# A bound of the logits taken from the weights in place of the data's norms, and index score tiles divided four and four over a batch

## The chip, the cores and the metric

The kernel runs on one core of one Trainium2 chip. The metric is the time on the device of one execution, in microseconds (us). Five engines work side by side, each with its own queue of instructions: TensorE (PE; its weight loads are listed as PEld), VectorE (DVE), ScalarE (ACT), GpSimd (POOL) and SyncE (SP), which here issues nearly all DMAs. They meet through semaphores.

## The reference

One transformer layer on x of shape (4, 1024, 128), with 16 heads of 8 channels. Beside the attention stands an index: it scores every earlier row, the 64 best rows of each row are kept, and all others are hidden from the softmax.

```python
# x: layer norm of the input; B, S, D = 4, 1024, 128
Q, K, V = heads of x @ qkv_w.T;  Q, K = _rope(Q), _rope(K)
iq = (x @ iq_w.T).reshape(B, S, 4, 64);  ik = x @ ik_w.T;  iw = x @ iw_w.T
dots = jnp.einsum('bthd,bsd->bths', iq, ik)
index_scores = jnp.sum(jax.nn.relu(dots) * iw[..., None], axis=2)
_, top_idx = jax.lax.top_k(jnp.where(causal, -1e9, index_scores), 64)
bias = 0 where a row is in top_idx, -1e30 elsewhere
logits = jnp.einsum('bhtd,bhsd->bhts', Q, K) / sqrt(8) + bias
out = jnp.einsum('bhts,bhsd->bhtd', softmax(logits), V) @ wo_w.T
# x + out, then x + ffn(layer norm): 128 -> 512, gelu, 512 -> 128
```

## The kernel before

It has three phases, one after the other, with a barrier between them.

**Projection phase** (`project_and_select_first`). The eight half batches n of 512 rows go through a software pipeline of rounds m = 0 to 8. In round m PE projects the index operands and values of half batch m (`index_phase`), turns the next normalised rows (`turn`), and projects queries and keys of half batch m - 1 (`head_phase`, each plain and with swapped channels for the rope). DVE multiplies by cosine and sine (`rope`), POOL adds (`rotate`), ACT and POOL split the result into three bf16 parts (`high`, `middle`, `low`), and SP stores them. `fill(m, q)` places the work of batch 0's index between these steps: PE makes score tiles (`dots`), ACT applies relu and the weights, POOL sums, and DVE selects.

A score tile (a "chunk" in the code, `CHUNKS`) is 128 rows by up to 512 columns for two of the four index heads; a batch has 24, in the order of its eight row tiles (row tile i has 2 chunks per 512 columns begun). Selection takes row tiles in pairs p = 0 to 3: eight rounds r of MAX8 and MATCH_REPLACE8 on each, and then L356, which writes what is hidden. Its cost rises with the columns, so pair 3 is the longest.

The bound: softmax subtracts from the logits one number that is at least as large as each. Before, it comes from the data: ACT squares the rotated queries and keys (`square`), PE sums the squares per head (`norms`), DVE keeps the running maximum (`take_peaks`), and after the last half batch two turns on PE, reductions on DVE and a root on POOL give one number. If the scaled bound is above SAFE = 40, each engine takes a second program with exact row maxima; otherwise the first.

**Attention phase** (`attend_all`), four batches b of 48 steps k each, in the order head group, half of the rows, key tile (`STEPS`). In a step PE makes the logits of step k + 1 (L1053, L1057), weighs values with the probabilities of step k (L1073, `weigh`), ACT computes the exponentials (L1171). Twelve steps are one head group hg. Beside batch b runs the index of a later batch: `chunks_of(b, k)` says which score tiles PE makes after step k (L269), ACT takes the relu (L280) and POOL combines them (L323 to L328, `combine`). ACT has a buffer of two score tiles and waits until POOL is done with the one two before. DVE selects for batch b + 1 (`select`), in an order set against the steps (`EVENTS`). In batch 0 stand all 24 score tiles of batch 1 and the first ("AHEAD") of batch 2; in batch b > 0 the rest ("BEHIND") of batch b + 1 and the AHEAD of batch b + 2. The last batch has none. SP loads the queries and keys of a head group after the logits two groups before it are made (`load_head_group`, 12 DMAs), and the index operands `idx` of batch b + 2 with four DMAs (`next_index`), on the same queue.

**Last phase** (`finish_all`): output projection, residual and feed-forward; the change does not touch it.

## Time and profile before

| | |
|---|---|
| median of 3 runs | 778.51 us (773.67 to 778.92) |
| the profiled execution's own time | 778.94 us |
| its span, first to last instruction | 777.1 us (1.84 us lie around it) |
| mean granted TensorE clock | 0.912 of full speed |
| busy: PE, ACT, DVE, POOL | 622.0, 505.0, 479.4, 327.9 us |
| projection phase | 0 to 203.3 us |
| attention batches (end of the logits) | 358.7, 482.1, 586.5, 682 us |
| last phase | 686 to 777.1 us |

A row of a timeline has the start, the length, the engine, the line, the operation and its operands, how many instructions were merged, and in brackets how long the engine had been idle and who ended that. The spans' ends of PE are modelled. All times are from the start of the span.

### The profile page before, as it was taken

To read this page: it belongs to the slowest core of one execution; us is meant where nothing else is said; L and a number is where in the kernel's file an instruction comes from. 1 tells how busy PE (TensorE), PEld (TensorE's weight loads), DVE (VectorE), ACT (ScalarE), POOL (GpSimd) and SP (SyncE) were. 2 spreads that over 40 slices of the span, in tenths; PEclk is the share of its full clock that TensorE was granted. 3 is DMA by queue.
4 is the path that set the end of the run, shared out by engine and by line. 5 is a ranking of instruction groups with operands and counts; after the bars stand their busy time and mean duration, and the time that the engine had idled before them with its cause. 6 is when DMAs were issued, how large, how long until landed. Compare 5 with 4: busy or idle time off the path is not lost. (4 is left out here: it accounts for less than half of the span.)

```text
span 777.1 us, 16229 instructions
## 1 busy us (share of the span) xinstructions
PE 622.0 (80%) x6116; PEld 251.7 (32%) x6116; DVE 479.4 (62%) x1133; ACT 505.0 (65%) x780; POOL 327.9 (42%) x431
## 2 busy tenths in 40 slices
PE   4887787741378895888989988989998989859996
PEld 2433343310122221232322322322223222237774
DVE  6168776689538498464879957779995000033441
ACT  3577777611256685776878877878887888824442
POOL 3168767742269683768562667463000000010110
PEclk9988799865598999998999999999999999959999
DMA  6012224461000308122133230321235522021210
GB/s 194 0 43 82 81 85 139 130 216 40 2 1 2 83 19 138 34 58 70 41 82 120 46 84 19 92 64 40 65 83 114 133 72 47 2 83 51 86 54 28
DMA packets 32417, 54.82 MB, mean 71 GB/s; under 512 B 3248, under 2 KB 22608, under 8 KB 29264
## 3 DMA queue, kind: packets, MB, share of 16 engines
q1 hardware_dynamic: 31760, 51.66, 25.5%
q0 software_dynamic: 576, 2.10, 0.9%
q8 instruction: 49, 0.80, 0.4%
q14 instruction: 32, 0.26, 0.1%
HBM read 38.51 MB, written 15.20 MB: 69 GB/s over the span
## 5 line engine op out<-in xcount | busy, mean ns | idle before, releaser
L1171 ACT ACTIVATE probs<-ps_s 128x1024 f32<-128x1024 f32 (+3 forms) x352 | 268.7, 819 | 39.4 <-PE ps_s L1057 37.8
L352 DVE MATCH_REPLACE8 index<-best,index 128x256 f32<-128x256 f32 (+7 forms) x256 | 188.2, 743 | 0.0
L349 DVE MAX8 best<-index 128x8 f32<-128x256 f32 (+7 forms) x256 | 180.5, 747 | 11.5 <-DVEq L207 11.4
L1073 PE MATMUL ps_o<-probs,v_op 128*9 128x512 f32 (+3 forms) x1536 | 163.7, 499 | 7.5 <-ACT out_t L1178 4.8
L1053 PE MATMUL ps_s<-hidden_t,identb 64*64 64x512 bf16 (+3 forms) x1408 | 122.5, 346 | 30.4 <-ACT probs L1171 26.6
L269 PE MATMUL dots_ps<-idx 64*128 64x512 f32 (+3 forms) x384 | 94.2, 569 | 42.7 <-ACT relu L280 35.8
L1057 PE MATMUL ps_s<-q_op,k_op 51*64 51x512 bf16 (+3 forms) x1408 | 118.2, 333 | 0.0
L280 ACT ACTIVATE relu<-dots_ps 128x1024 f32<-128x1024 f32 (+3 forms) x96 | 77.9, 811 | 57.7 <-PE dots_ps L269 39.1
L328 POOL TENSOR_TENSOR index<-index,relu 128x512 f32<-128x512 f32 (+3 forms) x108 | 109.5, 1014 | 9.0
L1288 DVE RECIPROCAL recip<-ps_t 128x16 f32<-128x16 f32 x32 | 8.1, 254 | 135.1 <-PE ps_t L1088 126.4
L1053 PEld LDWEIGHTS ps_s<-hidden_t,identb 64*64 64x64 bf16 x1408 | 41.1, 106 | 148.2 <-ACT probs L1171 86.6
L777 PE MATMUL psx<-xT,w 128*128 128x512 f32 x112 | 72.8, 789 | 10.8 <-DVE peak L555 6.6
L325 POOL TENSOR_SCALAR relu<-relu,iw_cur 128x512 f32<-128x512 f32 (+3 forms) x108 | 65.4, 605 | 32.9 <-POOLq L207 32.5
L1232 POOL DMA_DIRECT2D attn_rows<-rows_out x4 | 2.5, 636 | 144.7 <-DVE rows_out L1291 144.3
L269 PEld LDWEIGHTS dots_ps<-idx 64*128 64x128 f32 x384 | 31.0, 197 | 97.8 <-ACT relu L280 58.8
L323 POOL TENSOR_SCALAR index<-relu,iw_cur 128x512 f32<-128x512 f32 (+3 forms) x36 | 21.1, 586 | 76.7 <-POOLq L207 76.7
L1073 PEld LDWEIGHTS ps_o<-probs,v_op 128*9 128x9 f32 x1536 | 23.1, 88 | 67.8 <-issue 41.5
L1057 PEld LDWEIGHTS ps_s<-q_op,k_op 51*64 51x64 bf16 x1408 | 42.2, 108 | 7.4 <-issue 0.9
L777 PEld LDWEIGHTS psx<-xT,w 128*128 128x128 f32 x112 | 24.6, 242 | 43.3 <-issue 30.3
L649 ACT CAST parts<-rot 128x512 bf16<-128x512 f32 x16 | 9.9, 618 | 43.4 <-POOL rot L735 43.3
L1535 POOL TENSOR_TENSOR rstdf<-varf,powerf 128x4 f32<-128x4 f32 x8 | 8.1, 1013 | 64.9 <-DVE varf L1557 64.9
L1475 PE MATMUL psf<-w,h 128*128 128x128 f32 x256 | 30.6, 278 | 3.8 <-ACT h L1513 3.8
(95 smaller groups left out, 704.8 us busy)
## 6 DMA issues: line engine op xcount, KB each, us to landing
q_op<-q_parts SPq DMA_DIRECT2D x32, 192.0 KB
k_op<-k_parts SPq DMA_DIRECT2D x32, 192.0 KB
index_rows<-kept SPq DMA_DIRECT2D x6, 768.0 KB, 5.0
q_op<-q_parts SPq DMA_DIRECT2D x32, 128.0 KB
k_op<-k_parts SPq DMA_DIRECT2D x32, 128.0 KB
q_parts<-parts SPq DMA_DIRECT2D x8, 384.0 KB, 2.7
k_parts<-parts SPq DMA_DIRECT2D x8, 384.0 KB, 2.6
idx<-index_rows SPq DMA_DIRECT2D x6, 512.0 KB, 6.4
```

What stands on the lines that cost most here:

```text
L269: last = self.nc.tensor.matmul(self.dots_ps[:, e, 0:wd], self.idx[rows, d, P * i:P * (i + 1)], self.idx[rows, 2, c0:c0 + wd], start=True, ...
L280: self.nc.scalar.activation(self.relu[:, at:at + 2, 0:wd], self.dots_ps[:, :, 0:wd], ACT.Relu).then_inc(self.s_relu, 1)
L325: chain.link(nc.gpsimd.tensor_scalar(r, r, weight, 0.0, ALU.mult, ALU.add))
L328: last = nc.gpsimd.tensor_tensor(dst, dst, r, ALU.add)
L349: chain.mark(nc.vector.max(self.best[:, e], scores))
L352: chain.mark(nc.vector.match_replace(scores, self.best[:, e], scores, TAKEN))
L777: nc.tensor.matmul(ps[:, bank], w[:, COL[name]:COL[name] + P], xT[:, n % 3], start=True, stop=True).then_inc(s_mm[phase], 1)
L1053: nc.tensor.matmul(pair[out, e, 0:wd], identb[rows, rows], hidden_t[rows, j, t0:t0 + wd], start=True, stop=False)
L1057: last = nc.tensor.matmul(pair[out, e, 0:wd], k_op[part, r, 2 * p + e, P * j + rows.start:P * j + rows.stop], q_op[part, r, 2 * p + e, t0: ...
L1073: last = nc.tensor.matmul(ps_o[VW * hl:VW * hl + DK + 1, t0 - BANK * g:BANK], v_op[:, b % 2, j, HL * hg + hl, :], probs[:, k % PB, hl, 0:w ...
L1171: nc.scalar.activation(probs[:, k % PB, 2 * p:2 * p + 2, 0:wd], pair_banks[(2 * k + p) % banks][:, :, 0:wd], ACT.Exp, scale=LOGIT_SCALE).t ...
L1475: last = nc.tensor.matmul(ps[:, 7, P * j:P * (j + 1)], h[:, m, P * j:P * (j + 1)], w2[:, m], start=(m == 0), stop=(m == NH - 1))
```

## The change

The bound no longer looks at the data. With layer norm a row has a squared length of at most D = 128, so the largest eigenvalue of each head's Gram matrix of the weights bounds its queries and keys. PE makes both 128x128 Gram matrices from `w` (`gram_matrices`), DVE masks them to equal heads with a new constant table `same_head` (`mask_gram`), PE squares them (`square_gram`), DVE squares elementwise and sums rows (`sum_rows`), PE sums over a head (`sum_heads`), DVE multiplies queries' by keys' (`multiply_heads`), PE turns the result (`turn_products`), DVE takes the largest and compares (`largest_head`), POOL takes the eighth root, and DVE fills the row (`bound_row`). All of it stands in rounds 0 to 2; `square`, `norms`, `take_peaks` and the chain after round 8 are gone, with what waited for them.

In the attention phase AHEAD holds row tiles 0 to 3 (8 score tiles, before 16) and BEHIND tiles 4 to 7 (16, before 8). AHEAD begins at 0.66 of a batch's columns instead of 0.62 (batch 0) and 0.54 (batch 1); BEHIND ends at 0.54 instead of 0.40. In batch 1 `next_index` stands at hg 2 instead of hg 1. Score tiles of a batch: before 40, 24, 8, 0; now 32, 24, 16, 0. The score tiles of batch 1 keep their places in batch 0.

```diff
-AHEAD = [c for c, chunk in enumerate(CHUNKS) if chunk[0] < 6]
-BEHIND = [c for c, chunk in enumerate(CHUNKS) if chunk[0] >= 6]
+AHEAD = [c for c, chunk in enumerate(CHUNKS) if chunk[0] < 4]
+BEHIND = [c for c, chunk in enumerate(CHUNKS) if chunk[0] >= 4]
...
-BEHIND_AT = laid_out(BEHIND, 0.0, 0.40)
-AHEAD_AT = [laid_out(AHEAD, 0.62, 0.98), laid_out(AHEAD, 0.54, 0.98)]
+BEHIND_AT = laid_out(BEHIND, 0.0, 0.54)
+AHEAD_AT = laid_out(AHEAD, 0.66, 0.97)
...
+            def mask_gram():
+                dve.wait_ge(s_same, 16)
+                dve.wait_ge(s_gram, 1)
+                same = same_head[:].rearrange("p (o d) -> p o d", o=1).broadcast_to([P, 2, P])
+                nc.vector.tensor_tensor(gram[:], ps[:, 3, 0:2 * P].rearrange("p (a d) -> p a d", a=2), same,
+                                        ALU.mult).then_inc(s_masked, 1)
+
+            def sum_rows():
+
+                dve.wait_ge(s_gram2, 1)
+                g2 = ps[:, 4, 0:2 * P].rearrange("p (a d) -> p a d", a=2)
+                chain.link(nc.vector.tensor_copy(gram_sq[:], g2))
+                chain.link(nc.vector.tensor_tensor(gram_sq[:], gram_sq[:], gram_sq[:], ALU.mult))
+                nc.vector.tensor_reduce(row_sum[:], gram_sq[:], AX.X, ALU.add).then_inc(s_rows, 1)
...
+            def largest_head():
...
+                dve.wait_ge(s_hb, 1)
+                nc.vector.tensor_reduce(bound["value"][:, 0:1], ps[0:1, 3, 2 * P:3 * P], AX.X, ALU.max).then_inc(s_sqb, 1)
+                dve.wait_ge(s_sqb, 1)
+                safe = ((SAFE / LOGIT_SCALE) / D) ** 8
...
             for m in range(NA + 1):
                 if m + 2 < NA:
                     moments(m + 2)
+                if m == 0:
+                    mask_gram()
+                    sum_rows()
+                    multiply_heads()
+                if m == 1:
+                    largest_head()
+                if m == 2:
+                    bound_row()
                 fill(m, 0)
                 fill(m, 1)
-                if m >= 2:
-                    take_peaks(m - 2)
                 if m:
                     if m == 1:
                         nc.vector.memset(k_op[:], 1.0).then_inc(s_init, 1)
...
                         high(m - 1, a)
-                        square(m - 1, a)
...
+                if n == NA - 1:
+
+                    pe.wait_ge(s_rc, 2 * n - 1)
                 product(n, "q", 1, 0)
                 product(n, "qs", 2, 0)
-                if n:
-
-                    pe.wait_ge(s_peak, n)
+                if n == 0:
+
+                    pe.wait_ge(s_sqb, 1)
+                else:
                     pe.wait_ge(s_rc, 2 * n)
...
+            gram_matrices()
             for m in range(NA + 1):
                 if m < NA:
                     index_phase(m)
                 fill(m, 0)
+                if m == 0:
+                    square_gram()
                 if m < NA:
                     last_key(m)
                 if m + 1 < NA:
                     turn(m + 1)
+                if m == 0:
+                    sum_heads()
+                if m == 1:
+                    turn_products()
                 fill(m, 1)
...
-                    if index and hg == (1 if b else 2):
+                    if index and hg == 2:
                         next_index(b + 2)
```

On PE near the end of the projection phase, before (L826 is `norms`, L777 a projection, L269 score tiles, L856 and L859 the turns for the bound; L1004 turns the selection):

```order
L269 MATMUL dots_ps<-idx 128x512 x2
L777 MATMUL psx<-xT,w 128x512
L773 MATMUL psx<-ident,xn 128x128 x4
L826 MATMUL psx<-head_of,squares 128x16 x8
L777 MATMUL psx<-xT,w 128x512 x4
L269 MATMUL dots_ps<-idx 128x512 x4
...
L777 MATMUL psx<-xT,w 128x512
L826 MATMUL psx<-head_of,squares 128x16 x8
L777 MATMUL psx<-xT,w 128x512 x4
L826 MATMUL psx<-head_of,squares 128x16 x8
L777 MATMUL psx<-xT,w 128x512 x4
L826 MATMUL psx<-head_of,squares 128x16 x8
L856 MATMUL psx<-ident,peak 16x128 x2
L859 MATMUL psx<-ident,peak_product 1x16
```

and after, where the same lines have other numbers (L780 the projections, L776 the turn, L268 the score tiles):

```order
L268 MATMUL dots_ps<-idx 128x512 x2
L780 MATMUL psx<-xT,w 128x512
L776 MATMUL psx<-ident,xn 128x128 x4
L780 MATMUL psx<-xT,w 128x512 x4
L268 MATMUL dots_ps<-idx 128x512 x4
...
L780 MATMUL psx<-xT,w 128x512 x9
```

The projections now follow the turn or each other directly; nothing of the bound is left there.

On PE in batch 0, head group 2, before: steps 28 and 29, then the first score tile of batch 2.

```order
L1088 MATMUL ps_t<-ident,out_t 128x128 x4
L1053 MATMUL ps_s<-hidden_t,identb 64x512 x4
L1057 MATMUL ps_s<-q_op,k_op 64x512 x4
L1053 MATMUL ps_s<-hidden_t,identb 64x512 x4
L1057 MATMUL ps_s<-q_op,k_op 64x512 x4
L1073 MATMUL ps_o<-probs,v_op 9x512 x4
L269 MATMUL dots_ps<-idx 128x128 x2
```

After (L1085 is L1073, L1065 and L1069 the logits):

```order
L1100 MATMUL ps_t<-ident,out_t 128x128 x4
L1065 MATMUL ps_s<-hidden_t,identb 64x512 x4
L1069 MATMUL ps_s<-q_op,k_op 64x512 x4
L1065 MATMUL ps_s<-hidden_t,identb 64x512 x4
L1069 MATMUL ps_s<-q_op,k_op 64x512 x4
L1085 MATMUL ps_o<-probs,v_op 9x512 x4
...
L1065 MATMUL ps_s<-hidden_t,identb 64x512 x4
L1069 MATMUL ps_s<-q_op,k_op 64x512 x4
L1085 MATMUL ps_o<-probs,v_op 9x512 x4
L268 MATMUL dots_ps<-idx 128x128 x2
```

The first score tile of batch 2 stands two steps later, after step 31.

On SP in batch 1, before (L371, L373 are a head group's queries and keys, L251, L252 the index operands of batch 3):

```order
L371 DMA q_op<-q_parts 8x4096
L373 DMA k_op<-k_parts 8x4096
L251 DMA idx<-index_rows 128x2x512
L252 DMA idx<-index_rows 128x512
L251 DMA idx<-index_rows 128x2x512
L252 DMA idx<-index_rows 128x512
L371 DMA q_op<-q_parts 24x1x4096
```

and after (each line one less):

```order
L370 DMA q_op<-q_parts 8x4096
L372 DMA k_op<-k_parts 8x4096
L370 DMA q_op<-q_parts 24x1x4096
L372 DMA k_op<-k_parts 24x1x4096
...
L370 DMA q_op<-q_parts 8x4096
L372 DMA k_op<-k_parts 8x4096
L250 DMA idx<-index_rows 128x2x512
L251 DMA idx<-index_rows 128x512
```

The index operands stand behind the load of one more head group, the place that they have had in batch 0 all along.

## Rows read from the trace of the kernel before

**Rows 1.** Windows by head group: length, busy PE, PEld, DVE, ACT, POOL, clock, DMA share, GB/s.

```profile
358.70:394.00 35.30, 30.40 (x346) 10.03 (x349) 22.89 (x88) 25.65 (x37) 20.74 (x29) 0.90 0.24 61
...
449.90:482.10 32.20, 27.98 (x342) 9.44 (x338) 23.15 (x37) 25.76 (x38) 22.87 (x30) 1.00 0.22 51
482.10:513.40 31.30, 27.57 (x346) 9.39 (x343) 22.91 (x88) 24.69 (x36) 18.05 (x26) 1.00 0.26 69
513.40:540.10 26.70, 23.93 (x312) 7.10 (x312) 22.66 (x50) 21.33 (x30) 12.65 (x14) 1.00 0.26 61
...
563.10:586.50 23.40, 21.63 (x310) 6.78 (x312) 23.33 (x37) 19.21 (x29) 0.00 (x0) 1.00 0.30 69
```

**Rows 2.** Timeline of the first two rounds, DVE and PE.

```profile
1.92 3.47 DVE L558 MEMSET q_op<- 128x4096 uint32 x1 [0.92 <-DVE peak L557]
...
15.64 6.88 DVE L570 MEMSET k_op<- 128x8192 bf16 x1 [1.66 <-issue]
39.23 0.69 DVE L547 TENSOR_TENSOR by_cos<-psx,cos 128x512 f32<-128x512 f32 x1 [16.71 <-PE psx L777]
...
12.26 3.75 PE L777 MATMUL psx<-xT,w 128*128 128x512 f32 x4 [0.77 <-ACT xT L634]
```

**Rows 3.** Timeline of round 6: the ends of its two chains.

```profile
124.54 0.62 ACT L667 ACTIVATE squares<-rot 128x512 bf16<-128x512 f32 x1
125.08 0.79 ACT L280 ACTIVATE relu<-dots_ps 128x768 f32<-128x768 f32 x1
...
125.92 1.13 PE L269 MATMUL dots_ps<-idx 64*128 64x512 f32 x4 [3.90 <-ACT relu L280]
...
135.57 0.35 PE L826 MATMUL psx<-head_of,squares 128*128 128x16 bf16 x8
135.77 3.68 PE L777 MATMUL psx<-xT,w 128*128 128x512 f32 x8
```

**Rows 4.** Timeline of DVE at the end of the projection phase.

```profile
172.02 0.29 DVE L555 TENSOR_TENSOR peak<-psx,peak 128x128 f32<-128x128 f32 x1
172.22 0.69 DVE L547 TENSOR_TENSOR by_cos<-psx,cos 128x512 f32<-128x512 f32 x1
...
176.18 0.69 DVE L547 TENSOR_TENSOR by_cos<-psx,cos 128x512 f32<-128x512 f32 x1 [2.68 <-PE psx L777]
...
186.54 0.28 DVE L555 TENSOR_TENSOR peak<-psx,peak 128x128 f32<-128x128 f32 x1
...
187.14 2.21 DVE L349 MAX8 best<-index 128x8 f32<-128x896 f32 x2
```

**Rows 5.** Timeline around the first score tile of batch 2: SP, then PE.

```profile
295.08 0.39 SPq L251 DMA_DIRECT2D idx<-index_rows  x1
...
302.32 1.05 PE L1073 MATMUL ps_o<-probs,v_op 128*9 128x512 f32 x8
310.26 0.80 PE L269 MATMUL dots_ps<-idx 64*128 64x128 f32 x4 [6.89 <-DMA idx<-index_rows]
```

**Rows 6.** Timeline at the end of batch 0.

```profile
359.92 0.60 ACT L280 ACTIVATE relu<-dots_ps 128x512 f32<-128x512 f32 x1 [1.98 <-POOL index L328]
...
361.12 0.41 PE L1073 MATMUL ps_o<-probs,v_op 128*9 128x128 f32 x8 [1.89 <-ACT probs L1171]
```

**Rows 7.** Landing times of index operands: issues of 286 to 316, then of 409 to 440.

```profile
idx<-index_rows SPq DMA_DIRECT2D x2, 256.0 KB, 15.3
...
idx<-index_rows SPq DMA_DIRECT2D x2, 256.0 KB, 4.9
```

**Rows 8.** Timeline of batch 2's end: DVE's last write, PE's turn of it.

```profile
591.03 1.21 DVE L356 TENSOR_SCALAR hidden<-index 128x896 bf16<-128x896 f32 x2
...
592.83 0.61 PE L1004 MATMUL ps_t<-identb,hidden 128*128 128x128 bf16 x8
```

**Rows 9.** The same write of pair 2 beside POOL's work and without it.

```profile
147.31 2.74 DVE L356 TENSOR_SCALAR hidden<-index 128x640 bf16<-128x640 f32 x2
...
553.10 0.95 DVE L356 TENSOR_SCALAR hidden<-index 128x640 bf16<-128x640 f32 x2
```

More of the change, by code:

```diff
@@ L174, in chunks_of @@
     if b + 2 < B:
-        out += [(b + 2, c) for c in AHEAD_AT[min(b, 1)][k]]
+        out += [(b + 2, c) for c in AHEAD_AT[k]]
     return out
@@ L548, in rope @@
                 nc.vector.tensor_tensor(by_sin[:, a], ps[:, 2 + 2 * a], sin[:, cols], ALU.mult).then_inc(s_rc, 1)
-            def take_peaks(n):
-                dve.wait_ge(s_nm, n + 1)
-                if n:
-                    dve.wait_ge(s_peak, n)
-                nc.vector.tensor_tensor(peak[:], ps[:, 3, 0:2 * NT * HEADS], peak[:], ALU.max).then_inc(s_peak, 1)
-            chain.link(nc.vector.memset(peak[:], 0.0))
+            def mask_gram():
[4 more added lines that the diff above has]
+                                        ALU.mult).then_inc(s_masked, 1)
@@ new lines, in largest_head @@
+            def largest_head():
+                chain.mark(nc.vector.memset(bound["row"][:], 0.0))
+                chain.link(nc.vector.memset(bound["value"][:, 1:2], 0.125))
+                dve.wait_ge(s_hb, 1)
+                nc.vector.tensor_reduce(bound["value"][:, 0:1], ps[0:1, 3, 2 * P:3 * P], AX.X, ALU.max).then_inc(s_sqb, 1)
+                dve.wait_ge(s_sqb, 1)
+                safe = ((SAFE / LOGIT_SCALE) / D) ** 8
+                chain.link(nc.vector.tensor_scalar(bound["value"][:, 3:4], bound["value"][:, 0:1], safe, None, ALU.is_le))
+                chain.link(nc.vector.tensor_scalar(bound["exact"][:], bound["value"][:, 3:4], -1.0, 1.0, ALU.mult, ALU.add))
@@ L558, in _, with bound_row @@
+            def bound_row():
+                dve.wait_ge(s_root, 1)
+                chain.link(nc.vector.tensor_scalar(bound["value"][:, 3:4], bound["value"][:, 2:3], -1.01 * D, None,
+                                                   ALU.mult))
+                chain.link(nc.vector.tensor_scalar(bound["row"][:], bound["row"][:], bound["value"][:, 3:4], None, ALU.add))
             nc.vector.memset(q_op[:], 0.0).then_inc(s_init, 1)
@@ L575, in _ @@
                 fill(m, 3)
[L577 to L605 removed]
+            for p, r in FIRST_ROUNDS[-1]:
                 sel.select(dve, picks, 0, p, r)
@@ L661, in values @@
                 nc.scalar.copy(iw_all[:, tile:tile + 2, :], src[:, :, P:P + IH]).then_inc(s_v, 1)
-            def square(n, a):
-                if n:
-                    act.wait_ge(s_nm, n)
-                nc.scalar.activation(squares[:, a], rot[:, a], ACT.Square).then_inc(s_sq, 1)
             normalise(0)
@@ L841, in _ @@
                     turn(m + 1)
+                if m == 0:
+                    sum_heads()
+                if m == 1:
+                    turn_products()
                 fill(m, 1)
[L843 to L846 removed]
                 if m:
@@ L850, in _ @@
                 fill(m, 3)
-            norms(NA - 1)
-            pe.wait_ge(s_pk, 1)
-            pe.wait_ge(s_v, 2 * NA)
-            for a in range(2):
-                last = nc.tensor.transpose(ps[0:HEADS, 1, P * a:P * (a + 1)], peak2[:, a], ident[:])
-            last.then_inc(s_pt, 1)
-            pe.wait_ge(s_pk, 2)
-            nc.tensor.matmul(ps[0:1, 2, 0:HEADS], peak_product[:], ident[0:HEADS, 0:HEADS], start=True,
-                             stop=True).then_inc(s_hb, 1)
 def attend_all(nc, t, ident, identb, sel, v_all, q_op, k_op, bound, s_qk, ffn):
@@ L1640 @@
     eye = np.eye(P, dtype=f32)
-    head_of = np.zeros((P, HEADS), ml_dtypes.bfloat16)
-    head_of[np.arange(P), order // DK] = 1.0
+    head = order // DK
+    same_head = (head[:, None] == head[None, :]).astype(f32)
     given = {
-        "head_of": head_of,
+        "same_head": same_head,
         "x": np.asarray(inputs["L0_attn_x"]),
```

103 lines of the change are left out of this document (43 added, 60 removed).

## Prediction, made before the changed kernel was run

> **What bounds the kernel now.** I read the windows first, since the three phases have different limits. The projection phase has no full engine: it is a loop through all of them, seen in the timeline of one round [rows 3]. PE stands 3.90 us until ACT's relu at 125.08 frees a bank, and that relu is queued behind a square that ends when it starts. Ahead of it lie rope (DVE) and rotate (POOL). At 158.9 this turns: from there DVE works almost without a break, with all of pair 3's selection before it, and it sets the end of the phase [rows 4]. In the attention phase PE and ACT hand a pair of banks back and forth; a head group takes longer the more score tiles stand in it [rows 1]: 23.4 us in batch 2's head group 3 with none, 32.2 in batch 1's with nine ACT relus. On top lie two disturbances: PE waits 6.89 us for `idx` in batch 0 [rows 5], and at that batch's end ACT waits 1.98 us for POOL, PE then 1.89 us for ACT [rows 6]. DVE is the hidden second: in batch 2 its last write starts at 591.03 and takes 1.21 us, and PE turns it at 592.83 [rows 8], so it ends just in time.
>
> **Projection phase, the start.** DVE loses the memset of `peak` and the wait after it: the memset of `q_op` started at 1.92 after 0.92 us of idle [rows 2], and could start 1.0 earlier. The first moments stand behind it, so -1.0, or 0 if x lands no sooner. Against it stand the new products on PE. A product of 512 columns took 3.75 / 2 = 1.88 us at the low clock there [rows 2], so one of 128 columns about 0.47. The two Gram matrices (0.94) have the 0.77 us gap before the projection at 12.26, 0.2 over; their two squares (0.94) have no cover; the sum over heads, two columns wide, lies in the gap before the next projection; the turn of 128 columns costs 0.24 to 0.47. Sum +1.5. DVE's own part waits for PE twice, and behind it are queued the moments of half batch 3 (wanted only two rounds later) and above all the memset of `k_op`, 6.88 us long, which used to lie in an idle stretch of 16.71 us before the rope at 39.23 [rows 2]. It now starts after the turned products, near 33.5, and ends near 40.5, when the projections for the rope, themselves 1.5 later, are ready as well. I cost it at nothing beyond the 1.5; its cover is used up, and each us that the chain is late costs a us: bound +4. POOL's wait for the comparison, ahead of its first sums, ends near the same time. Net +0.5, bounds -1 and +5.
>
> **Each round.** Rounds 1 to 6 lose one square on the chain: 125.08 - 124.54 = 0.54, so 6 x 0.54 = 3.2; the other square lay beside POOL's second rotate. Rounds 2 to 7 lose the norms between turn and projection: 135.77 - 135.57 = 0.20 [rows 3], six times, 1.2. DVE's wait for the norms goes too, but what is late next is the projection for the rope, which follows in the same PE queue. Together -4.4; at the least the norms alone, -1.2; at the most, were the second square on the chain too, -7.6.
>
> **The end.** From 158.9 DVE is the path. It loses the peaks at 172.02 (0.20 to the next start) and the 2.68 us in which the rope at 176.18 waited: PE could not start the keys' product until those peaks were taken [rows 4]. After the change it waits only for the ropes of the round before, and both products are made long before DVE has done its three rounds of pair 3. Between the last rounds stood the bound's steps; 186.54 to 187.14 is one such gap of 0.60 [rows 4], and there are four more, of 0.33, 0.52, 0.36 and, at the end, 0.51: together 2.3. So -5.2; at least -2.9 if PE is still late for the rope. Projection phase: 0.5 - 4.4 - 5.2 = **-9.1**.
>
> **The wait for idx in batch 0.** The load is issued at 295.08, behind a head group's 12 DMAs, and PE resumes at 310.26 [rows 5]. Nothing moves these. But the first score tile of batch 2 stands two steps later. A step of 512 columns without a score tile is 2.55 us (starts 299.77 and 302.32 of its weighing, the second in [rows 5]). PE reaches the tile at 302.32 + 1.05 + 2 x 2.55 = 308.5 instead of 303.4, and waits 1.8: -5.1. After the wait the clock was at half (the window 308 to 314 had 0.50), which cost about 2 us; I take half of that back: -1.0. Bounds -5 and -9.
>
> **The end of batch 0.** Nine score tiles stood in its last head group, and POOL fell behind [rows 6]; what followed ran at the low clock, and batch 1's first head group took 35.3 us at a mean clock of 0.90 where batch 2's, with the same score tiles and turns, took 31.3 at 1.00 [rows 1]. Now four stand there, spread out. -4.0; bound 0 if another wait drops the clock.
>
> **The moved tiles.** Eight score tiles, row tiles 4 and 5, go from batch 0 to batch 2; batch 1 gives eight and takes eight. Their price is the difference of batch 1's and batch 2's last head groups, 32.2 - 23.4 = 8.8 [rows 1]: batch 0 -8.8, batch 2 +8.8, net 0. A second reading, batch 2's head group 1 with two or three tiles against one without, is (26.7 - 23.4) / 2.5 = 1.3 a tile, so +10.6 in the worst case: bound +2. Nothing of it hides behind DVE, since PE and ACT are the pair that runs out of time.
>
> **idx in batch 1.** The load now stands behind a head group's load as it did in batch 0, where its last part landed 15.3 us after the issue, and not alone, with 4.9 [rows 7]. By the steps it meets the same first score tile after step 31, so it waits the same 1.8, with up to a us for the clock: **+2.8** where there was no wait. Bounds 0 and +9 (the whole of batch 0's stall).
>
> **DVE in batches 1 and 2.** Pair 2 may now start only when tiles 4 and 5 are scored beside the same batch, pair 3 when tile 7 is, after step 24. By batch 2's windows, 31.3 + 26.7 plus seven more tiles (7.7) and 10 us for the step, relu and POOL put that 76 us into the batch; DVE began pair 3 at 554.46, 72 us in, but its norms will be 4 us later too. It then ends near 597 and PE, 8.8 later, wants it at 601.6. So a slack of 5 us and no term. In the projection phase the write of pair 2 took 2.74 us beside POOL's work, in batch 2 without it 0.95 [rows 9]; POOL is now awake at more of these writes, 1.8 us each, two of them in this batch: 3.6 us of the slack of 5. The Trainium skill, page "SBUF — State Buffer", section "Who interferes with whom", has the rule behind such a row: DVE in a two-port mode and GpSimd lock each other out for a whole instruction. By that rule, were every one of pair 2's and pair 3's passes hit, the selection would be last; the trace speaks against it, as MAX8 and MATCH_REPLACE8 of one shape have one mean with POOL busy and without.
>
> **Sum.** Projection -9.1; idx -6.1; end of batch 0 -4.0; tiles 0; idx in batch 1 +2.8: -16.4. 778.94 - 16.4 = 762.5 us for an execution like the profiled one, which lies 0.4 above the median of the three runs; so **762 us**.
>
> **Rivals.**
> - *Bigger gain.* Both idx waits are gone because the loads land sooner, the clock stays up (-1.0 - 1.8 - 1.8 - 1.0), and the start costs nothing: 762 - 7 = 755. Landings varied from 4.9 to 15.3; for it speaks only that batch 0's load ran beside more traffic. 12%.
> - *The attention phase gives nothing.* The waits move: batch 1 takes over the whole of batch 0's stall (+9 instead of +2.8), at the same total of tiles. Then -9.1 - 6.1 - 4.0 + 9 = -10.2, 768. For it: the same order of DMAs as in batch 0. Against: the first tile is two steps later. 13%.
> - *The memset of `k_op` becomes the path.* The Gram chain crosses between PE and DVE four times; if it is 4 us late, all is: 766. 8%.
> - *Slower.* POOL, with two thirds of a batch's tiles in 0.54 of batches 1 and 2, falls behind; pair 3 starts late, and DVE ends each of the two batches. In batch 0, with all 24 tiles in the first half, POOL ended tile 7 at 297.8, some 6 us after PE. It decides from 10 + 5 = 15 us behind PE, and only a lag of 25 in both (2 x 10 = 20, against 16.4) makes the kernel slower: 766 with 17 us, 782 with 25. 4%.
> - *Not what it says.* The bound from the weights is looser, and above 40 every engine takes the program with exact row maxima. From the reference's weights I work it out as 28.7, against 17.7 for the one from the data; so it stays. If not, the 16 maxima of each of 32 groups, at the 0.75 us that DVE's passes of such widths took, add 380 us. 1%.
>
> **How the numbers follow.** The forecast holds 62%, 757 to 768 by its own bounds. The range should leave out the exact program, the worst of POOL and the far ends of two rivals: **752 to 771**. About 1% (7.8 us) is what a measurement of this kernel can tell from no change. Faster by more: the forecast, the bigger gain and most of the two middle rivals, 0.83; within 1%: the rest of these, 0.12; slower 0.05.
>
> **What would show it.** The projection phase ends near 194 instead of 203.3, with the ropes of the last round back to back. The first rope starts near 40 and the memset of `k_op` ends just before it. PE waits about 1.8 us for idx in batches 0 and 1. No wait of ACT for POOL at batch 0's end, and batch 1's first head group near 34.5 us with nine tiles. Batch 2 takes about 113 us instead of 104.4. Wrong would make me: PE waiting for DVE at the start of batch 3, relus waiting for POOL in batches 1 and 2, or a first rope after 43.

## The result and the profile after

The changed kernel took **756.9 us** (median of 4 runs, 754.1 to 758.5) where the kernel before took 776.1 beside it (4 runs, 773.4 to 778.9): a ratio of 0.975, 95% interval 0.971 to 0.979, faster. The forecast was 762 us, range 752 to 771. The comparisons with the kernel before take its runs on the chip of the same series (medians 774.7 to 774.8); where kernels of two series are compared, in experiments 10 to 12, these medians agree within 0.2 us.

The profiled execution took 758.49 us; its span is 756.6, mean clock 0.921 (before 777.1 and 0.912): 20.5 us of span less. The projection phase ends, by DVE's last work, at 188.4 instead of 202.8 (-14.4, forecast -9.1); the rest is 6.1 us shorter. First the head groups' windows, as in [rows 1]: batch 1's first, its last, batch 2's first two and its last.

```profile
329.70:363.10 33.40, 29.05 (x358) 10.34 (x354) 26.78 (x95) 25.79 (x38) 20.93 (x30) 1.00 0.23 64
...
425.10:453.30 28.20, 26.20 (x330) 8.21 (x326) 19.57 (x31) 23.28 (x34) 14.11 (x21) 1.00 0.24 57
453.30:486.70 33.40, 29.05 (x358) 10.34 (x354) 26.78 (x95) 25.79 (x38) 20.75 (x30) 1.00 0.24 65
486.70:516.60 29.90, 27.57 (x328) 8.35 (x324) 24.24 (x52) 24.33 (x34) 21.41 (x28) 1.00 0.23 55
...
541.80:565.10 23.30, 21.60 (x310) 6.79 (x307) 23.22 (x36) 19.23 (x29) 0.00 (x0) 1.00 0.30 70
```

Batch 1's first head group now has 8 score chunks instead of 5 and takes 33.4 us at the full clock, where it took 35.3 at 0.90. (Chunks are counted here and below by PE's rows in the window; by its steps the head group has 9 instead of 6.) One without a chunk stays at 23.3.

The first rounds, DVE then PE, as in [rows 2] (the turned products' maximum is `L579`):

```profile
1.66 3.47 DVE L591 MEMSET q_op<- 128x4096 uint32 x1 [1.66 <-PEq L1663]
...
26.83 0.28 DVE L579 TENSOR_REDUCE bound<-psx 1x1 f32<-1x128 f32 x1 [4.63 <-PE psx L847]
...
29.23 6.88 DVE L609 MEMSET k_op<- 128x8192 bf16 x1 [1.77 <-issue]
36.03 0.63 DVE L548 TENSOR_TENSOR by_cos<-psx,cos 128x512 f32<-128x512 f32 x1
...
11.03 1.06 PE L831 MATMUL psx<-w 128*128 128x128 f32 x4
11.91 3.59 PE L780 MATMUL psx<-xT,w 128*128 128x512 f32 x4
15.42 0.34 PE L800 MATMUL psx<-w,xT 128*64 128x64 f32 x4
...
30.65 3.70 PE L780 MATMUL psx<-xT,w 128*128 128x512 f32 x8
34.28 0.92 PE L268 MATMUL dots_ps<-idx 64*128 64x384 f32 x4
```

`k_op`'s memset ends as the first rope starts, while PE had finished its products for it by 34.3: the memset is what the rope waits for. But that rope starts at 36.0, not at 39.2. Why it is early all the same stands in PE's rows: the values' products at 15.42 take 0.34 us. In the kernel before the same four took 0.48:

```profile
15.94 0.48 PE L797 MATMUL psx<-w,xT 128*64 128x64 f32 x4
```

The granted clock of that stretch reads 1.00 all the same, here in the kernel before (columns as above):

```profile
16.00:20.00 4.00, 4.00 (x26) 3.16 (x25) 4.00 (x1) 1.03 (x3) 0.57 (x2) 1.00 0.00 0
```

The round that answers to [rows 3], PE, and DVE at the end of the phase, as in [rows 4]:

```profile
117.87 2.08 PE L268 MATMUL dots_ps<-idx 64*128 64x512 f32 x4 [3.38 <-ACT relu L279]
...
128.90 3.60 PE L780 MATMUL psx<-xT,w 128*128 128x512 f32 x8
```

```profile
162.92 0.68 DVE L548 TENSOR_TENSOR by_cos<-psx,cos 128x512 f32<-128x512 f32 x1
...
164.12 0.68 DVE L548 TENSOR_TENSOR by_cos<-psx,cos 128x512 f32<-128x512 f32 x1
...
187.18 1.22 DVE L355 TENSOR_SCALAR hidden<-index 128x896 bf16<-128x896 f32 x2
188.86 0.48 DVE L1336 MEMSET ps_o<- 128x512 f32 x1 [0.47 <-PEq L380]
```

The last of these rows, the memset of `ps_o`, in the kernel before:

```profile
203.50 0.48 DVE L1324 MEMSET ps_o<- 128x512 f32 x1 [0.70 <-PEq L381]
```

The last ropes stand back to back, and that memset has moved from 203.50 to 188.86.

PE at the first score chunk of batches 2 and 3, as in [rows 5], and the landing times of idx, as in [rows 7]:

```profile
294.17 0.49 PE L268 MATMUL dots_ps<-idx 64*128 64x128 f32 x4 [2.67 <-DMA idx<-index_rows]
...
416.65 0.49 PE L268 MATMUL dots_ps<-idx 64*128 64x128 f32 x4 [2.60 <-DMA idx<-index_rows]
```

```profile
idx<-index_rows SPq DMA_DIRECT2D x2, 256.0 KB, 15.1
...
idx<-index_rows SPq DMA_DIRECT2D x2, 256.0 KB, 16.4
```

Both batches wait 2.6 us, and both loads land after 15 to 16 us. ACT's wait for POOL and PE's for ACT [rows 6] are gone: in the window 329.7 to 363.1 ACT waits 0.6 us for POOL, once. At batch 2's end DVE's last write is at 568.63 and PE turns it at 571.23 [rows 8], with no wait of PE for it.

### The profile page after: what moved, and what is told of

Read it like the earlier page. It is cut to its first block and busy times, and to the rows that moved or that the text cites. A ratio compares the mean times of both kernels' runs of the same rounds, so it can differ in the third digit from the quotient of the medians.

```text
span 756.6 us, 16059 instructions
## 1 busy us (share of the span) xinstructions
PE 608.7 (80%) x6060; PEld 245.8 (32%) x6060; DVE 479.6 (63%) x1128; ACT 496.7 (66%) x764; POOL 326.2 (43%) x431
## 5 line engine op out<-in xcount | busy, mean ns | idle before, releaser
L1085 PE MATMUL ps_o<-probs,v_op 128*9 128x512 f32 (+3 forms) x1536 | 163.2, 498 | 5.8 <-ACT out_t L1190 5.4
L1065 PE MATMUL ps_s<-hidden_t,identb 64*64 64x512 bf16 (+3 forms) x1408 | 121.8, 344 | 31.0 <-ACT probs L1183 26.9
L268 PE MATMUL dots_ps<-idx 64*128 64x512 f32 (+3 forms) x384 | 95.3, 575 | 38.4 <-ACT relu L279 33.1
L1069 PE MATMUL ps_s<-q_op,k_op 51*64 51x512 bf16 (+3 forms) x1408 | 117.4, 331 | 0.0
L1065 PEld LDWEIGHTS ps_s<-hidden_t,identb 64*64 64x64 bf16 x1408 | 41.0, 106 | 153.1 <-ACT probs L1183 93.0
L1300 DVE RECIPROCAL recip<-ps_t 128x16 f32<-128x16 f32 x32 | 8.2, 255 | 128.5 <-PE ps_t L1100 119.4
L780 PE MATMUL psx<-xT,w 128*128 128x512 f32 x112 | 63.8, 707 | 2.5 <-ACT kept L653 2.3
L268 PEld LDWEIGHTS dots_ps<-idx 64*128 64x128 f32 x384 | 30.9, 197 | 91.0 <-ACT relu L279 55.1
L1016 PE MATMUL ps_t<-identb,hidden 128*128 128x128 bf16 x144 | 13.0, 231 | 39.9 <-DVE ps_o L1336 37.4
L1085 PEld LDWEIGHTS ps_o<-probs,v_op 128*9 128x9 f32 x1536 | 23.0, 88 | 65.9 <-issue 40.5
L1069 PEld LDWEIGHTS ps_s<-q_op,k_op 51*64 51x64 bf16 x1408 | 42.1, 108 | 6.6 <-issue 0.5
L780 PEld LDWEIGHTS psx<-xT,w 128*128 128x128 f32 x112 | 22.7, 222 | 34.1 <-issue 29.4
## 6 DMA issues: line engine op xcount, KB each, us to landing
index_rows<-kept SPq DMA_DIRECT2D x6, 768.0 KB, 4.3
```

The lines of the kernel that those rows point to most:

```text
L268: last = self.nc.tensor.matmul(self.dots_ps[:, e, 0:wd], self.idx[rows, d, P * i:P * (i + 1)], self.idx[rows, 2, c0:c0 + wd], start=True, ...
L780: nc.tensor.matmul(ps[:, bank], w[:, COL[name]:COL[name] + P], xT[:, n % 3], start=True, stop=True).then_inc(s_mm[phase], 1)
L1065: nc.tensor.matmul(pair[out, e, 0:wd], identb[rows, rows], hidden_t[rows, j, t0:t0 + wd], start=True, stop=False)
L1069: last = nc.tensor.matmul(pair[out, e, 0:wd], k_op[part, r, 2 * p + e, P * j + rows.start:P * j + rows.stop], q_op[part, r, 2 * p + e, t0: ...
L1085: last = nc.tensor.matmul(ps_o[VW * hl:VW * hl + DK + 1, t0 - BANK * g:BANK], v_op[:, b % 2, j, HL * hg + hl, :], probs[:, k % PB, hl, 0:w ...
```

## The experiments

Times are medians; each series ran on one chip with the kernel before between.

| kernel | us | range | ratio to before | 95% interval |
|---|---|---|---|---|
| bound alone | 763.9 | 762.2 to 767.7 | 0.986 | 0.983 to 0.989 |
| split alone | 768.0 | 762.9 to 774.7 | 0.990 | 0.987 to 0.993 |
| before, gap filled | 772.5 | 770.0 to 774.0 | 0.997 | 0.995 to 0.999 |
| changed, memset ahead | 756.3 | 753.3 to 759.9 | 0.975 | 0.972 to 0.977 |
| changed again | 754.8 | 754.0 to 758.7 | 0.973 | 0.970 to 0.977 |
| idx at head group 1 | 749.1 | 748.0 to 753.7 | 0.967 | 0.963 to 0.971 |
| changed, with squares | 756.9 | 752.6 to 760.7 | 0.974 | 0.970 to 0.978 |
| memset in halves | 750.6 | 748.2 to 752.7 | 0.968 | 0.964 to 0.971 |
| halves and idx | 748.3 | 744.1 to 750.9 | 0.966 | 0.961 to 0.970 |
| six ahead, dense | 767.8 | 764.6 to 769.1 | 0.991 | 0.988 to 0.995 |
| six ahead, spread | 755.0 | 751.3 to 755.3 | 0.974 | 0.970 to 0.977 |
| halves and idx again | 745.1 | 744.5 to 751.5 | 0.963 | 0.959 to 0.968 |

**1. The bound alone.** The changed kernel with the split of before:

```
-AHEAD = [... if chunk[0] < 4]        +AHEAD = [... if chunk[0] < 6]
-laid_out(BEHIND, 0.0, 0.54)          +laid_out(BEHIND, 0.0, 0.40)
-laid_out(AHEAD, 0.66, 0.97)          +[laid_out(AHEAD, 0.62, 0.98), laid_out(AHEAD, 0.54, 0.98)]
-if index and hg == 2:                +if index and hg == (1 if b else 2):
```

> The new bound alone; the split of the score tiles, their steps and the idx loads are those of the kernel before. My theory takes the two halves of the change as independent: the projection phase ends as in the changed kernel, near 188.4 us instead of 202.8, so -14.4, and the attention phase is that of before, with PE's wait of about 6.9 us for idx in batch 0: 776.1 - 14.4 = 762. Rival: part of the attention phase's gain in the changed kernel came from the bound (a warmer clock, or POOL and DVE further ahead at its start); then the attention phase is shorter than before's here as well, by up to 7 us, and the time is near 757.

Measured 763.9 against 774.8: -10.9. Its `ps_o` memset is at 188.45 as in the changed kernel, and from there to the end of the span it takes 572.0 us, against 573.6 in the kernel before; 1.5 of these 1.6 us lie in the first head group, ahead of all that the split touches. Nothing of the split's gain is here, and the rival is out.

**2. The split alone.** The same lines the other way round, in the kernel before.

> The kernel before with the attention phase's half of the change alone: four tiles ahead and four behind, the new stretches of steps, and idx loaded at head group 2 in both batches. The same theory: projection phase as before (ends near 203), attention phase 7 us shorter, so 776.1 - 6.6 = 769.5, with PE waiting about 2.7 us for idx in each of batches 0 and 1. Rival: the attention phase gains only together with the shorter projection phase; then 773 to 776.

Measured 768.0: -6.9. The two halves together, -17.8, stand against -19.2 for the whole change (756.9 to 776.1) and -19.9 in its second series (754.8 to 774.7). Each median is known to some 2.5 us, and within that the halves add; the rival is out. Its profile held something I had not expected. Up to the first rope it is the kernel before, instruction by instruction, but PE's first values and DVE's first rope are these:

```profile
12.26 3.55 PE L777 MATMUL psx<-xT,w 128*128 128x512 f32 x4 [0.77 <-ACT xT L634]
15.74 0.34 PE L797 MATMUL psx<-w,xT 128*64 128x64 f32 x4
...
32.47 0.69 DVE L547 TENSOR_TENSOR by_cos<-psx,cos 128x512 f32<-128x512 f32 x1 [9.76 <-PE psx L777]
```

The rope starts at 32.47, where it started at 39.23 in the profiled execution of before [rows 2]. So that execution was a late one, and the comparison of two profiles, -14.4 in the projection phase, holds several us of that. The times say the same: of the 57 runs of the kernel before in the four series 34 lie between 773 and 776 and 17 above 778.

**3. The gap filled.** The kernel before with two products nobody reads:

```
 pe.wait_ge(s_w, 16)
+for a in range(2):
+    cols = w[:, 2 * P * a:2 * P * a + P]
+    nc.tensor.matmul(ps[:, 3, P * a:P * (a + 1)], cols, cols, start=True, stop=True)
```

> The kernel before with two products of 128 columns of the weights with themselves added on PE, ahead of its first projection. Nobody reads them. They fill the stretch before the projection at 11.9 us. Theory (the filled gap brings the full clock earlier): the values' products of the first round, 0.48 us each before, take 0.34 from 15 us on as in the changed kernel, the product that took 3.78 us takes 1.98, the first rope starts near 36 instead of 39.2, and all later ropes are 2 to 3 us earlier: 776 - 2.5 = 773.5. Rival: the clock rises early in the changed kernel because of the three later products of the bound (squares, sums, turn), not of the first two; then the first rope stays at 39.2 and the time at 776.

PE's first rows and DVE's first rope, from its timeline:

```profile
11.29 1.06 PE L836 MATMUL psx<-w 128*128 128x128 f32 x4
12.17 3.08 PE L777 MATMUL psx<-xT,w 128*128 128x512 f32 x4
15.18 0.34 PE L797 MATMUL psx<-w,xT 128*64 128x64 f32 x4
...
31.91 0.69 DVE L547 TENSOR_TENSOR by_cos<-psx,cos 128x512 f32<-128x512 f32 x1 [9.17 <-PE psx L777]
```

Measured 772.5, all 12 runs between 770.0 and 774.0: none near 779. PE has no gap between its first turn and its projection, and is at the fast rate from 15.2 us on. That the late executions vanish in 12 runs, and the median falls by 2.3, speaks for the theory, though only one late execution of the kernel before was profiled. The other half of the expectation was wrong in size (the first rope at 31.9, not 36), since an early execution of the kernel before has it at 32.5 anyway.

**4. The memset ahead.**

```
 if m == 1:
+    nc.vector.memset(k_op[:], 1.0).then_inc(s_init, 1)
     largest_head()
```

(and not before the rope).

> The changed kernel with DVE's memset of k_op ahead of the largest head product's maximum instead of behind it. Theory (the memset, 29.2 to 36.1 us, is what the first rope waits for, as the products for it stood at 34.3): it now starts right behind the head products, fills DVE's wait for PE's turn of the products (4.6 us), and the first rope starts up to 3.5 us earlier, near 33 to 34.5, which every later rope keeps: 756.9 - 2.5 = 754. Against it stands that the maximum comes up to 2.3 us later, and with it PE's keys' product, whose bank it frees. Rival: the keys' product becomes late instead and the first rope stays within 1 us of 36.0: 756 to 757.

Its timeline: DVE's memset, maximum and first rope; POOL's power, with the wait for the maximum; PE's wait and the products for the rope:

```profile
22.78 6.88 DVE L602 MEMSET k_op<- 128x8192 bf16 x1 [1.66 <-issue]
...
29.98 0.28 DVE L579 TENSOR_REDUCE bound<-psx 1x1 f32<-1x128 f32 x1
...
37.12 0.69 DVE L548 TENSOR_TENSOR by_cos<-psx,cos 128x512 f32<-128x512 f32 x1 [6.50 <-PE psx L780]
...
30.34 0.54 POOL L749 TENSOR_TENSOR bound<-bound 1x1 f32<-1x1 f32 x1 [7.19 <-DVE bound L579]
...
32.04 1.23 PE L268 MATMUL dots_ps<-idx 64*128 64x256 f32 x4 [3.53 <-ACT relu L279]
33.20 5.78 PE L780 MATMUL psx<-xT,w 128*128 128x512 f32 x8
```

Measured 756.3, no gain. Neither theory had the reason. The maximum comes 3.15 us late (29.98 for 26.83), POOL, which waits for it ahead of its first sums, sits 7.19 us, ACT's relu waits for the sums, and PE for the relu. After that wait PE's eight products take 5.78 us where they took 3.70 (the granted clock is 0.50 from 32 to 36 us), and the rope is at 37.1. The wait that the change gave POOL is the path as soon as the maximum is late.

**5. The changed kernel again**, as the base of its series.

> The changed kernel itself once more, as the base that the kernels run beside it are compared with. The bound alone gave 763.9 and the split alone 768.0 against 774.8 for the kernel before, so -10.9 and -6.9; if the two halves only add, 757.0. In the executions so far the kernel before had its first rope at 39.2 us in one profile and, with the same instructions up to there, at 32.5 in another (the split alone), where its first products were faster from 15.7 us on; the changed kernel should have its first rope near 36 here again, as its products were fast from 15.4 us on in both profiles that I have of it. Rival: the changed kernel has late executions too, with a first rope beyond 39 and some 4 us more in its time.

Measured 754.8, first rope at 36.06: in its second profile as in its first. Its ten runs lie between 754.0 and 758.7.

**6. idx at head group 1.** `if index and hg == 2:` becomes `hg == 1`, for both batches.

> The changed kernel with idx loaded at head group 1 instead of 2, in batches 0 and 1. Theory (PE's two waits for idx, 2.67 and 2.60 us, come from the load's issue just before the step that reads it, and the clock falls behind them): both waits vanish, and with the clock 1 or 2 us more, so -5 to -8: 750. The issue now stands ahead of head group 3's load, which lands up to 3 us later, but that is wanted only 29 us after. Rival: the DMA queue's wait for the batch's last reader of the old idx now holds up the head group's load behind it, or the waits are taken over by the next thing that is late; then 755 to 757.

Measured 749.1: -5.8. No wait for idx is left. Where SP issues idx and then the head group's load now, and how long idx's second part takes to land:

```profile
274.56 0.39 SPq L250 DMA_DIRECT2D idx<-index_rows  x1
...
276.49 0.67 SPq L370 DMA_DIRECT2D q_op<-q_parts  x1
```

```profile
idx<-index_rows SPq DMA_DIRECT2D x2, 256.0 KB, 5.1
```

SP waits till 274.56 for the last reader of the old idx, and the head group's load is issued 4.8 us later than in the changed kernel (271.7), which no later row waits for. Alone on the queue idx lands in 5.1 us, not 15.1. The waits themselves were 5.3 us in all.

What the clock does behind such a wait differs from one execution to the next. Here is batch 1's head group with the wait, in the changed kernel and then in that of experiment 8, whose attention phase is the same and whose PE waits the same 2.6 us:

```profile
393.03:425.07 32.04, 26.27 (x316) 8.21 (x312) 28.50 (x48) 21.89 (x32) 12.13 (x21) 0.89 0.54 100
...
386.70:416.17 29.47, 23.63 (x316) 7.53 (x312) 25.92 (x44) 22.09 (x32) 10.82 (x19) 1.00 0.58 108
```

So behind the wait the clock costs up to 2.5 us, or nothing. Both profiled executions of the changed kernel, 758.5 and 758.7 us, are the highest of their series, and over batches 0 and 1, from head group 1's load to batch 2's first, the profile of the changed kernel is 9.3 us longer than that of experiment 6. The medians' 5.8 is the fairer price.

**7. The squares kept.** `nc.scalar.activation(squares[:, a], rot[:, a], ACT.Square)` behind each cast, and POOL's wait for it, as before.

> The changed kernel with the 16 squares kept on ACT (written to a tile that nobody reads, and waited for by POOL as before). It prices the term that I put at 0.54 us for each of six rounds: theory +3.2 in the projection phase, 760. Rival one: both squares of a round lie on the chain, +6.5 or more. Rival two: none does, the rounds' gain came from the norms' products and waits; then within 1 us of the changed kernel.

DVE's first rope and the last round's first, from its timeline:

```profile
35.63 0.63 DVE L550 TENSOR_TENSOR by_cos<-psx,cos 128x512 f32<-128x512 f32 x1
...
166.33 0.68 DVE L550 TENSOR_TENSOR by_cos<-psx,cos 128x512 f32<-128x512 f32 x1
```

From the first rope to the last round's: 130.7 us, where the changed kernel takes 126.9 (36.06 to 162.98). So the squares are worth 3.8 us, a little over the theory's 3.2; eight of the ten profiles with the new bound and without squares lie between 125.8 and 127.2, and the other two have the round of 24.4 us that experiments 9 and 11 speak of. Round by round it is not six times 0.54: the second and third round, from 54.06 and from 75.47, are longer by 1.6 and 0.9, three are longer by 0.3 to 0.5, and two not at all. In the third PE waits 3.90 us for ACT's relu where it waits 3.38 without the squares, so the 0.54 is there. Both rivals are out by the profile; the times (+2.1) alone would not tell.

**8. The memset in halves.**

```
 if m == 1:
+    nc.vector.memset(k_op[:, 0], 1.0)
     largest_head()
...
-    nc.vector.memset(k_op[:], 1.0).then_inc(s_init, 1)
+    nc.vector.memset(k_op[:, 1], 1.0).then_inc(s_init, 1)
```

> The changed kernel with DVE's memset of k_op cut into two halves of about 3.4 us: one ahead of the largest product's maximum, in DVE's wait of 4.63 us for PE's turn, the other where the whole one stood. When the whole one was moved ahead, the maximum came 3.15 us late, POOL's power behind it too, ACT's relu waited for POOL's sums, PE 3.53 us for the relu, and the first rope came at 37.1. Theory: half fits into the wait, the maximum is at most 1 us late, and the first rope starts when PE's products are ready, near 33 to 34: 2 us or so earlier in time, 755 where the changed kernel gives 757. Rival: what the start gains is taken back in the rounds that follow, since they wait for something else (relu or POOL); within 0.5 us of the changed kernel.

DVE's two halves, the maximum between them and the first rope:

```profile
21.70 3.47 DVE L602 MEMSET k_op<- 128x4096 bf16 x1 [0.80 <-issue]
...
25.80 0.28 DVE L579 TENSOR_REDUCE bound<-psx 1x1 f32<-1x128 f32 x1 [0.35 <-PE psx L848]
...
27.35 3.47 DVE L610 MEMSET k_op<- 128x4096 bf16 x1 [0.92 <-DVE exact L583]
31.71 0.69 DVE L548 TENSOR_TENSOR by_cos<-psx,cos 128x512 f32<-128x512 f32 x1 [0.89 <-PE psx L781]
```

Measured 750.6: -4.2, more than expected. The first half lies in the wait for the turn, of which 0.35 us is left; the second ends at 30.8, and the rope at 31.71 waits for PE again. That is 4.3 us ahead of the changed kernel's rope, but 1.0 of it is not the memset: PE's products for the rope start at 29.62 for 30.65, since the fast rate came at 14.4 us in this execution and at 15.4 in that. The rope starts 2.1 us after its products here; in the changed kernel that would be 32.7, and it starts at 36.0. So the memset was on the path, by 3.3 us.

**9. Both.**

> Both improvements together: k_op's memset in two halves and idx loaded at head group 1. Alone they gave 750.6 and 749.1 where the changed kernel gave 754.8 beside them: -4.2 and -5.8. They lie in different phases, so if they add it gives 745. Rival: the idle stretch and clock at the start of the attention phase take part of it back, 747 to 749.

Measured 748.3, a time in the rival's range, but by the profile hardly for its reason: the stretch that the rival names, from the memset of `ps_o` to head group 1's load, takes 51.5 us instead of 50.5. The profile has the first rope at 32.24 and then one round of 24.4 us (70.03 to 94.44), where the same round takes 20.0 in the changed kernel. The six runs are three between 744.1 and 746.5 and three between 750.2 and 750.9, and the profiled one is of the latter.

**10. Six tiles ahead, dense.** The kernel of experiment 6 with `chunk[0] < 6` ahead and `>= 6` behind.

> Prices the moved tiles by themselves: the changed kernel with idx at head group 1 (749.1, no wait for idx), and row tiles 4 and 5 back in the part that is scored a batch ahead (six tiles ahead, two behind), the stretches of steps as in the changed kernel. My term for the moved tiles was 0, so 749 if nothing else comes with it. Rival one, the end of batch 0: 36 chunks instead of 20 stand in its last third of steps, POOL falls behind and ACT waits for it, the clock drops, as I argued for -4.0: 753 or more. Rival two: PE and ACT are less loaded in batch 2, which shortens it by more than batch 0 grows; 745 or less.

Measured 767.8: +18.8. The last head group of batch 0 and the first of batch 1, then one relu of the former:

```profile
300.40:337.60 37.20, 31.08 (x354) 10.25 (x350) 24.77 (x38) 27.70 (x41) 33.25 (x46) 0.99 0.19 44
337.60:371.12 33.52, 30.57 (x342) 10.15 (x340) 22.15 (x83) 23.89 (x34) 14.16 (x19) 0.85 0.24 64
```

```profile
335.50 0.60 ACT L279 ACTIVATE relu<-dots_ps 128x512 f32<-128x512 f32 x1 [2.96 <-POOL index L327]
```

The expectation's 36 and 20 chunks are miscounted: by the kernel's lists the last two head groups of batch 0 hold 16 instead of 8. In the last one POOL is busy 33.3 of 37.2 us and ACT waits for it; the kernel of experiment 6 takes 28.2 us there. Batch 1's last head group is the same (37.7). The next one has 4 chunks instead of 8 and takes as long, 33.5, at a clock of 0.85. Rival one, and more than I had put on it.

**11. Six tiles ahead, spread.** The same with `laid_out(BEHIND, 0.0, 0.40)` and `laid_out(AHEAD, 0.54, 0.98)`.

> The run before put six tiles ahead into the last third of a batch's steps and gave 767.8 where four gave 749.1; in its profile the last head group took 37.2 us with 11 score chunks and POOL busy for 33.3 of them, and the next ran at a clock of 0.85. Here the same six tiles ahead and two behind, idx at head group 1, but laid over 0.54 to 0.98 and 0 to 0.40 of a batch's steps. Theory (the moved tiles themselves are neutral, it is their density that costs, through POOL): most of the 18.8 us comes back, 752 to 755, and no head group takes more than 34 us. Rival: a tile scored a batch ahead costs more than one behind wherever it stands; then 760 or more.

The same two windows, batch 0's last head group and batch 1's first:

```profile
306.57:338.82 32.25, 28.03 (x342) 9.44 (x339) 22.64 (x37) 25.81 (x38) 22.86 (x30) 1.00 0.22 50
338.82:370.12 31.30, 27.57 (x346) 9.40 (x342) 22.92 (x88) 24.70 (x36) 18.22 (x26) 1.00 0.26 69
```

Measured 755.0: 12.8 of the 18.8 are back, as the theory said. With 8 chunks in batch 0's last head group, not the 10 of the kernel before, batch 1's first takes 31.3 us at the full clock, where before it took 35.3 at 0.90 [rows 1]. So those 4 us come from the density of the last steps, not from the number of tiles. From head group 1's load to batch 3's first, batches 0 to 2 take here 95.9, 119.4 and 104.4 us (242.92 to 562.62), in that of experiment 6 86.1, 118.4 and 111.8 (238.73 to 555.09): the moved tiles give -9.8 in batch 0 and +7.4 in batch 2, with batch 1's -0.9 in all -3.3. The stretches of steps differ as well, so this prices the tiles and their place together. What is left of the 5.9 us between the medians lies, by the profiles, ahead of head group 1's load, where they differ by 4.2 us (242.92 for 238.73): this execution too has a round of 24.4 us, from 72.95 on, where that of experiment 6 takes 20.0. That is not the tiles' doing, since the index of a later batch begins only in the attention phase.

**12. Both again.**

> The kernel with both improvements once more, as its first six times (748.3, 744 to 751) don't tell whether they add (745) or not (748 to 749). In its first profile the clock was 0.50 through all of 80 to 90 us, and that round took 24.4 us from rope to rope where the kernel with the divided memset alone took 20.3. Theory: that is an accident of one execution, the two gains add, and the median is 745 to 747. Rival: an earlier first rope meets a later return of the clock each time; 748 or more, and the profile again has a round of 24 us.

Measured 745.1, first rope at 32.62, and rounds of the usual length. The windows of 80 to 90 us, in the earlier profile of this kernel, in this one, and in that of experiment 11:

```profile
80.00:90.00 10.00, 10.00 (x37) 5.23 (x34) 4.83 (x11) 5.90 (x16) 6.16 (x8) 0.50 0.22 79
```

```profile
80.00:90.00 10.00, 9.96 (x46) 5.40 (x47) 5.41 (x13) 8.62 (x20) 7.97 (x11) 0.84 0.22 79
```

```profile
80.00:90.00 10.00, 8.76 (x29) 3.83 (x26) 7.71 (x23) 8.16 (x17) 8.54 (x10) 0.50 0.23 79
```

In the first PE was busy all through and at half clock; that round lasted 24.4 us, here 20.0. The theory is right that the rounds of 24.4 us don't come each time, but they are no accident of one execution either: experiment 11's profile has the same one. The times of this kernel fall into two groups to match, eight of twelve between 744.1 and 746.5 and four between 750.2 and 751.5. What decides between the two is not shown. In the lower group the gains add (754.8 - 4.2 - 5.8 = 744.8, median of all twelve 745.7), and this version beats both kernels: 0.963 (0.959 to 0.968) of before.

## Why the prediction came out as it did

The direction was right, and the size was short by some 3 us: forecast -16.4, measured -19.2 and -19.9. The time was 5.1 us too high; 2.8 is that, the rest the base. I summed against one execution of 778.94 us, which I took to lie 0.4 above the median. It was a late one: the medians of the 11 to 23 runs of each later series are 774.7 to 774.8. Three runs had not shown the two groups. By halves, the bound alone gave -10.9 for a forecast of -9.1, and the split alone -6.9 for -7.3.

By the steps, the projection phase from three differences that leave the late start out (the gap-filled kernel before against the bound alone):

- *The start* (+0.5 forecast) was wrong. I gave the memset a price from 0 to +4 and took 0 for the forecast, and 8% to the rival that it becomes the path. It did: the first rope is at 35.82 against 31.91, +3.9, of which the memset is 3.3 (experiment 8) and the new products the other 0.6 (PE starts the rope's products at 30.44 for 29.82), where I had 1.5 for them. The 0 came from the execution that I read: in a late one the products for the rope are ready only near 39, and a memset that ends then costs nothing; in the others they are ready between 32 and 33. Against this stands what I had not seen: the Gram products close the gap ahead of the first projection, and the fast rate comes by 16.5 us in each of the twelve profiles with the gap filled. That is worth the 2.3 us of experiment 3. I had counted these products as a cost (0.20 over the gap) and the low rate as given.
- *The rounds* (-4.4): 131.9 to 126.7 from the first rope to the last round's, -5.2. The squares gave 3.8, where I had 3.2, but not in equal parts as I had it. The norms' 1.2 stays open: 5.2 less 3.8 would leave 1.4 for them, but the split alone, which has squares and norms, takes 130.7 for its rounds as well, the same as the squares without norms.
- *The end* (-5.2): from the last round's first rope to the memset of `ps_o` 31.3 us became 25.9, -5.3. Right in both parts.
- *Not forecast*: the first head group, from that memset to the next load, takes 50.5 us instead of 51.7. I did not try why. These four and the 2.3 make -10.1, of the -10.9 that the bound alone gave.
- *idx in batch 0* (-6.1): the wait fell from 6.89 to 2.67, -4.2 for the -5.1 forecast. The load lands as late as before, after 15.1 us; the term was mis-sized because the two steps ahead of the tile take 4.3 us (286.19 to 290.45), not 2 x 2.55: the step of 2.55 that I took held a turn of 0.66 besides. The clock in that head group's window is still 0.94.
- *idx in batch 1* (+2.8): a wait of 2.60, and a clock of 0.89 in its window. By the same reasoning as in batch 0, and right in kind, with the same two steps taken as too long. The 1.0 us that I put on the clock in each batch is inside the 0 to 2.5 us that experiment 6 shows behind a wait. Loading idx one head group earlier, in both batches, was worth 5.8.
- *The end of batch 0* (-4.0): the dip is gone, as forecast. Experiments 10 and 11 show the cause: chunks per step at the end of a batch, through POOL.
- *The moved tiles* (0): from head group 1's load on batch 0 fell by 13.0 (255.50 to 358.73, now 239.42 to 329.69), with the idx wait, batch 1 rose by 0.2, and batch 2 by 7.4 for the 8.8 forecast. Measured apart (experiment 11 against 6) the tiles give -3.3, so a small gain where I had none.
- *DVE's slack* held: nothing waits for DVE at batch 2's end. Pair 2's write, which I feared for, takes 0.95 us in batches 1 and 2 as in [rows 9]. Others are drawn out: pair 1's at 374.74 and 498.34 to 1.25 us for 0.69, pair 3's at 330.07 and 453.67 to 1.60 for 1.22. The Trainium skill, page "SBUF — State Buffer", section "Who interferes with whom", says that DVE in a two-port mode and GpSimd shut each other out for a whole instruction. The traces don't show whether that is what lengthens these writes; none of them made PE wait, so the forecast's choice to give it no time was right.

The forecast's range held the time; its lower neighbour, the bigger gain at 755, is nearer to the changed kernel's time than the forecast, but not for its reasons: neither idx wait was gone, and the start was not free.

## What to carry to other kernels

When a change takes the idle stretch behind which a long instruction lay, price that instruction in full, and look whether it can be cut in two: here it cost 3.3 us of the path, and cutting it gave 4.2 in the time. Before the sum, ask how the profiled execution stands among more runs than three, and compare two profiles only where their first instructions run at the same rate. When something odd in a profile is taken for an accident, look for it in the other profiles, and for groups in the times. Work laid ahead into the last steps of a stage costs by its density on the slowest engine that serves it, not by its amount.

## What the runs showed of the hardware

- One program starts in two ways. With a gap of 0.77 us ahead of PE's first long products the fast rate came at 15.7 us in one profile, and in another only beyond 27.6 (0.48 against 0.34 us for the same products); with the gap filled it came between 14.4 and 15.5 in eleven profiles and at 16.5 in a twelfth. The clock's column reads 1.00 in both, so only the durations tell it.
- The fall of the clock behind a wait lasts differently in two executions of the same instructions. Behind a wait of 3.4 us on PE, near 76 us, the granted clock was 0.50 over all of 80 to 90 us in one profile and 0.84 on the mean in another (a round of 24.4 us against 20.0); behind a wait of 2.6 us a head group took 32.0 us at 0.89, or 29.5 at 1.00.
- A memset of half the width took 3.47 us, the whole 6.88: no cost of its own for the second one but a start of about 0.9 us.
- 256 KB of idx behind nothing landed in 5.1 us, behind a head group's twelve issues in 15.1 and 16.4.
